# Top-32 attention by subtraction, an fp16 split of the first MLP matmul, destinations on GpSimd, and a new sequence of the block

## The chip, the cores and the metric

One core of a Trainium2 chip runs the whole program. The metric is device microseconds of that core. The engines are TensorE (PE; PEld is its weight load), VectorE (DVE), ScalarE (ACT), GpSimd (POOL) and SyncE (SP), which issues most transfers. Each takes its instructions in the order written and waits where a semaphore has not been reached.

## The reference

A gated cross-attention layer with a long convolution and an MLP, then a mixture of experts (MoE). B = 32 sequences of T = 128 tokens with D = 128 features; G = 77 context rows; H = 4 heads; K_TOP = 32; 8 experts, 2 for a token.

```python
scores = jnp.einsum('bthd,bghd->bhtg', Q, K) / np.sqrt(DH).astype(np.float32)
topv, topi = jax.lax.top_k(scores, K_TOP)
probs = jax.nn.softmax(topv, axis=-1)
attn = jnp.zeros_like(scores).at[bi, hi, ti, topi].set(probs)
attn_mean = attn.mean(axis=1)
c_t = jnp.einsum('btg,bgd->btd', attn_mean, V)
x = layernorm(x_text, g_norm_in, b_norm_in)
x = x * (1.0 + mod_gate * scale_in) + mod_gate * shift_in   # from c_t @ W_film_in
y = s4d(x, ...)                                             # convolution over T
y = y * (1.0 + mod_gate * scale_out) + mod_gate * shift_out # from c_t @ W_film_out
xt = x_text + y
h = layernorm(xt, g_ffn, b_ffn)
h = jax.nn.gelu(h @ W1 + b1, approximate=False) @ W2 + b2
xt = layernorm(xt + h, g_norm_out, b_norm_out)
```

The outer function adds tanh(g_xattn) times this to x, normalizes, routes every token to its two best of 8 experts (W1 to 512 features, relu, W2 back) and adds the weighted sum times tanh(g_ffn).

## The kernel before

**Attention** takes GROUP = 4 sequences a pass, N = 8 passes. Passes 0, 1 and 7 are written out; 2 to 6 are a hardware loop (`steps_of`), in which `apart` puts a small memset or addition between some instructions. In a pass each engine works on three passes at once: statistics and normalization of the next, top-k of this one, and what follows the weights of the one before. VectorE (`dve_a`) does the statistics of the next pass, then for each head four rounds of MAX8 (`top`, 8 values) and MATCH_REPLACE8 (they become PICKED in `left`) for four sequences. After the first round `neg_max` lets ScalarE compute `P = exp(S - max)` of all 77 scores (`exp_a`, L417). One round into the next head `select_a` (L408) multiplies P by (left == PICKED) and sums it to `total`. At the end `share_a` (L424, L426) makes 1/total times the mask; GpSimd multiplies all of P by it (`weights_a`, L434, 128x1232); TensorE sums heads by matmuls with the identity (`attnT_a`, L445); then AT, cT, CT, the film matmuls (L477), FO and the rows of the film parameters on ScalarE, and `xin_a` on GpSimd.

**Tail and convolution.** After the last pass the share and the weights are followed by the same chain once more. ScalarE has there `rev_high` (L600) and the scaled copy `W1g` of the MLP's first weights (L1669). 384 matmuls of the convolution follow.

**The block** is a skewed pipeline of STEPS = 11 steps over the 8 groups of 512 tokens, with an order written out by hand for each engine (`pe_step`, `act_step`, `dve_step`, `pool_step`). Step i runs the MLP of group i, the last normalization of group i-1, the routing of group i-2 and, on GpSimd, the indirect scatters of the 8 row blocks of group i-3 into expert lists in memory (`rows`, L914). GpSimd also computes 1/sqrt(variance) for three normalizations a step (`norm_factors`: `pow` L695, multiply L697). From step 5 to 10 each step also does 8 tiles of 128 tokens of one expert (`tile`): TensorE turns the rows (L1077), `up_c` in fp16 high and low parts (L1099 to L1106), relu on ScalarE (L1126), the low part on VectorE (L1130), `down_c` (L1116 to L1119), the result to SBUF on VectorE (L1138), and an indirect scatter on GpSimd (L1144). Where a result row goes is `dest`, one VectorE operation a tile (`dest_c`, L1091), whose operands came with the tile. 23 tiles remain after the last step. The MLP's first matmul is fp32 (`up_b`, L745) of `W1g` with `hT`, which ScalarE copies from PSUM (`tr1ev_b`, L739); four chunks of 128 features.

In names, `Y`, `TOEP` and `FO` are large buffers whose parts hold other tensors at other times.

## Time and profile before

| what | value |
|---|---|
| median of 3 runs | 656.19 us (654.6 to 656.67) |
| the profiled execution's own time | 653.95 us |
| its span | 652.1 us |
| mean granted TensorE clock | 0.836 |
| busy: PE, DVE, ACT, POOL | 457.6 (70%), 486.5 (75%), 277.7 (43%), 354.3 (54%) us |

| stage | us from the start | PE | DVE | ACT | POOL busy us |
|---|---|---|---|---|---|
| loads, first statistics, kernel | 0 to 47.6 | 11.0 | 33.5 | 22.4 | 38.9 |
| attention passes 0 to 4 | to 195.2 | 103.3 | 140.7 | 63.3 | 84.0 |
| attention pass 5 | to 223.8 | 19.1 | 27.7 | 12.5 | 16.5 |
| attention passes 6, 7 | to 277.4 | 38.8 | 53.2 | 23.2 | 23.3 |
| tail of attention | to 300.5 | 16.8 | 7.8 | 6.2 | 6.2 |
| convolution | to 322.7 | 22.1 | 2.1 | 2.4 | 10.1 |
| block, steps without tiles | to 417.9 | 61.6 | 70.3 | 53.6 | 51.3 |
| block, steps with tiles | to 572.7 | 134.4 | 108.0 | 72.5 | 102.0 |
| 23 last tiles | to 624.0 | 49.5 | 25.1 | 21.7 | 20.1 |
| sums of tiles, stores | to 652.1 | 0.9 | 18.0 | 0.0 | 1.9 |

An engine that is busy for nearly all of a stage sets its length. Where none is, an order of waits through several does, and the busy times say only who has room. Issuing and waiting are not busy time.

### The profile page before, as it was taken

The page shows a single profiled execution, that of the slowest core. Times are in us where ns is not written, and L with a number is a line of the kernel's source. Part 1 is how long each engine was busy: PE and PEld are TensorE (multiplying, and loading weights), DVE is VectorE, ACT ScalarE, POOL GpSimd, SP SyncE. Part 2 cuts the span into 40 slices and gives each one's busy share as a digit, 9 for nine tenths or more (in the row PEclk, how much of TensorE's full clock was granted, in tenths as well). Part 3 has the DMA queues.
Part 4 walks back from the last instruction along what each step waited for, and adds up shares of the span by engine and source line. Part 5 has one row for each costly group of instructions (what it writes and reads, how often), then busy time and mean ns, then how long its engine had stood idle before and what let it go on. Part 6 is the DMA issues. An engine that isn't in the chain of part 4 may idle for free.

```text
span 652.1 us, 14465 instructions
## 1 busy us (share of the span) xinstructions
PE 457.6 (70%) x3710; PEld 339.8 (52%) x3710; DVE 486.5 (75%) x2923; ACT 277.7 (43%) x658; POOL 354.3 (54%) x438
## 2 busy tenths in 40 slices
PE   0426387968668486687755587798988987899930
PEld 0315374654526354346734465486767866777720
DVE  7948999999999999931247778776767777544448
ACT  5704343635335263421066455556353544344400
POOL 5999173564837453226334447657575775734420
PEclk9997567878777787976578897999999987999975
DMA  4000028438080000000160001212211222422146
GB/s 140 23 1 3 13 20 154 87 66 152 0 152 7 0 0 1 1 0 5 47 241 1 0 13 38 66 38 72 59 54 55 75 67 63 117 58 59 43 154 253
DMA packets 58741, 39.13 MB, mean 60 GB/s; under 512 B 40184, under 2 KB 52536, under 8 KB 58424
## 3 DMA queue, kind: packets, MB, share of 16 engines
q1 hardware_dynamic: 52912, 28.27, 17.8%
q0 software_dynamic: 4320, 8.92, 4.1%
q10 hardware_dynamic: 1448, 1.19, 0.7%
q8 instruction: 31, 0.51, 0.3%
q14 instruction: 30, 0.25, 0.1%
HBM read 26.22 MB, written 12.14 MB: 59 GB/s over the span
## 4 chain that ended last, share of the span: by engine, by line
DVE 37%; PE 31%; POOL 14%; issue 10%; ACT 4%; DMA 2%; DVEq 0%; POOLq 0%; SPq 0%; ACTq 0%
DVE top L388 9%; DVE left_odd L392 7%; DVE Y L392 6%; PE PS L1116 5%; PE PS L767 4%; PE PS L1104 3%; POOL rs L695 3%; POOL TOEP L1545 3%; DVE Y L408 3%; DVE X L1153 3%; PE PS L1099 3%; PE PS L1106 2%; POOL XS L914 2%; PE PS L1117 2%; PE PS L1105 2%
## 5 line engine op out<-in xcount | busy, mean ns | idle before, releaser
L1144 POOL DMA_INDIRECT YP<-TOEP x71 | 69.1, 974 | 64.2 <-DVE TOEP L1091 28.5
L1130 DVE SCALAR_TENSOR_TENSOR TOEP<-PS,TOEP 128x512 f16<-128x512 f32 x71 | 48.9, 689 | 61.5 <-ACT TOEP L1126 61.5
L445 PE MATMUL PS<-ident,Y 128*77 128x128 f32 x256 | 45.4, 359 | 47.1 <-POOL Y L434 47.1
L914 POOL DMA_INDIRECT XS<-XIN x64 | 62.9, 983 | 24.8 <-issue 19.5
L445 PEld LDWEIGHTS PS<-ident,Y 128*77 128x77 f32 x256 | 43.9, 210 | 49.3 <-issue 43.8
L1126 ACT ACTIVATE TOEP<-PS 128x512 f16<-128x512 f32 x71 | 42.3, 596 | 59.5 <-PE PS L1106 58.7
L1106 PE MATMUL PS<-TOEP 128*128 128x128 f16 x284 | 61.6, 231 | 0.0
L1104 PE MATMUL PS<-TOEP 128*128 128x128 f16 x284 | 61.1, 230 | 0.0
L1105 PE MATMUL PS<-TOEP 128*128 128x128 f16 x284 | 60.1, 226 | 0.0
L1116 PE MATMUL PS<-TOEP 128*128 x284 | 55.2, 275 | 6.3 <-DVE TOEP L1138 3.8
L695 POOL TENSOR_TENSOR rs<-mv,mhalf 128x4 f32<-128x4 f32 x24 | 34.1, 1422 | 38.4 <-DVE mv L687 34.5
L392 DVE MATCH_REPLACE8 Y<-top,Y 128x77 f32<-128x77 f32 x256 | 53.8, 218 | 0.0
L388 DVE MAX8 top<-Y 128x8 f32<-128x77 f32 x320 | 51.8, 220 | 0.0
L1117 PE MATMUL PS<-TOEP 128*128 x284 | 50.8, 219 | 0.0
L417 ACT ACTIVATE Y<-Y,neg_max 128x77 f32<-128x77 f32 x128 | 35.2, 348 | 29.1 <-DVE neg_max L395 29.0
L286 ACT ACTIVATE xl<-X,rs 128x128 f32 (+1 forms) x32 | 13.2, 481 | 76.5 <-POOL rs L272 45.0
L1085 ACT ACTIVATE TOEP<-PS 128x256 f16<-128x256 f16 x71 | 27.0, 381 | 40.9 <-PE PS L1077 39.4
L477 PE MATMUL PS<-WF,CT 128*128 128x512 f32 x64 | 44.2, 779 | 0.0
L392 DVE MATCH_REPLACE8 left_odd<-top,left_odd 128x77 f32<-128x77 f32 x192 | 40.3, 217 | 0.0
L767 PE MATMUL PS<-W,TOEP 128*128 128x128 f32 x256 | 37.1, 311 | 0.0
L1116 PEld LDWEIGHTS PS<-TOEP 128*128 128x128 f16 x284 | 27.7, 98 | 17.4 <-issue 9.1
L767 PEld LDWEIGHTS PS<-W,TOEP 128*128 128x128 f32 x256 | 35.2, 223 | 2.2 <-issue 2.2
(279 smaller groups left out, 1376.1 us busy)
## 6 DMA issues: line engine op xcount, KB each, us to landing
TOEP<-kpad SPq DMA_DIRECT2D x8, 1024.0 KB, 8.9
TOEP<-XS SPq DMA_DIRECT2D x71, 65.0 KB
TOEP<-in_E SPq DMA_DIRECT2D x2, 2048.0 KB, 10.9
FO<-YP SPq DMA_DIRECT2D x8, 512.0 KB, 6.7
X<-in_x SPq DMA_DIRECT2D x8, 256.0 KB, 6.5
out<-X SPq DMA_DIRECT2D x8, 256.0 KB, 3.0
YP<-TOEP POOLq DMA_INDIRECT x71, 2.3
XS<-XIN POOLq DMA_INDIRECT x64, 2.3
```

Of the source, the lines that this page charges most:

```text
L388: nc.vector.max(top[:, r, j, :], src).then_inc(st.max_done, 1)
L392: nc.vector.match_replace(l[:, j, :], top[:, r, j, :], src, PICKED).then_inc(repl_done, 1)
L445: last = nc.tensor.matmul(PS[0:G, 3, j * T:(j + 1) * T], A[:, h, j, :], ident[:, :], start=h == 0, stop=h == H - 1)
L695: nc.gpsimd.tensor_tensor(rst[:, 1, :], mvt[:, :, 1], mhalf[:, :], ALU.pow).then_inc(signal, 1)
L767: last = nc.tensor.matmul(o, hid[:, c, j * T:(j + 1) * T], W2[:, c, :], start=False, stop=c == CH - 1, skip_group_check=True)
L914: nc.gpsimd.indirect_dma_start(out=XS.ap(), out_offset=bass.IndirectOffsetOnAxis(ap=slots[:, s, n:n + 1], axis=0), in_=xrow[:, s, n % GROU ...
L1104: nc.tensor.matmul(o, w[0], x[0], start=False, stop=False, skip_group_check=True)
L1105: nc.tensor.matmul(o, w[0], x[1], start=False, stop=False, skip_group_check=True)
L1106: last = nc.tensor.matmul(o, w[1], x[0], start=False, stop=c == CH - 1, skip_group_check=True)
L1116: nc.tensor.matmul(o, h[0], E2s[:, bass.ds(e, 1), c, :], start=c == 0, stop=False, skip_group_check=True)
L1117: nc.tensor.matmul(o[:, D:], h[1], E2s[:, bass.ds(e, 1), c, 0:D], start=False, stop=c == CH - 1, skip_group_check=True)
L1144: nc.gpsimd.indirect_dma_start(out=YP.ap(), out_offset=bass.IndirectOffsetOnAxis(ap=dest[:, j:j + 1], axis=0), in_=ys[:, j % YS_RING, :], ...
```

## The change

**Top-k by subtraction.** `select_a` is gone. Four `left` buffers hold the remaining scores of the four heads, two of them in the space of `W1g` and `W2` (so W2 is loaded after the last use, by SP, and `W1g` is written later). ScalarE computes the exponentials of what was *not* picked (`dropped_a`, in place in `left`, 16 of 128x77 a pass; PICKED gives 0) and of the 32 picked values (`chosen_a`, 16 of 128x32). GpSimd subtracts the former from P (`drop_a`, 4 of 128x308), which leaves P at the picked places. VectorE sums the 32 picked exponentials in one TENSOR_REDUCE (`share_a`), which now stands in the next pass after two rounds of head 0. `weights_a` moves to the next GpSimd pass. The hardware loop and its small extra instructions are gone: eight passes are written out. The orders of all four engines in a pass are new.

**MLP.** `hT` and the scaled W1 are kept as fp16 high and low parts; `up_b` makes three fp16 products a chunk. Added: `hlow_b` on VectorE, `w1_high` on ScalarE, `w1_low` on VectorE; gelu divides by M_UP = 64.

**Destinations.** `dest_c` is a GpSimd `tensor_scalar`; it stands in `begin_gps` (two) and in front of each scatter of a tile (`tile_gps`).

**Sequence of a block step.** Rewritten on all engines. TensorE: `begin_pe` right behind `up_b(0,1)`, `tr1_b` and `up_b(2,3)` behind tile 2. ScalarE: `n3_b` first. VectorE: slots first, `xt_add_b` behind tile 2, `xt2_stats_b` behind tile 6. GpSimd: as in the diff.

```diff
         left = [scratch(GROUP * G).rearrange("p (j g) -> p j g", j=GROUP),
                 sb("left_odd", [128, GROUP, G])]
-        top = sb("top", [128, ROUNDS, GROUP, 8])
+        W1g = sb("W1g", [D, HID])
+        left += [w[:, 0:GG].rearrange("p (j g) -> p j g", j=GROUP)
+                 for w in (W1g[:, :], W2[:, :, :].rearrange("p c d -> p (c d)"))]
+        heads = FO[:, B - GROUP:B, :].rearrange("p j d -> p (j d)")
+        chosen = heads[:, 0:H * GROUP * K_TOP].rearrange("p (h j n) -> p h j n", h=H, j=GROUP)
+        top = heads[:, H * GROUP * K_TOP:2 * H * GROUP * K_TOP].rearrange("p (s r j n) -> p s r j n", s=H, r=ROUNDS, j=GROUP)
...
-                    if h:
-                        select_a(eng, i, h - 1)
-            eng.sem_clear(st.max_done)
-
-        def select_a(eng, i, h):
-            wait(eng, st.exp_done, i, PER["exp"], (h + 1) * GROUP)
-            eng.wait_ge(repl_done_of[h % 2], ROUNDS * GROUP)
-            apart(eng, i)
-            for j in range(GROUP):
-                p = P[:, h, j, :]
-                nc.vector.scalar_tensor_tensor(out=p, in0=left[h % 2][:, j, :], scalar=PICKED, in1=p, op0=ALU.is_equal,
-                                               op1=ALU.mult, accum_out=total[:, h, j:j + 1]).then_inc(st.sel_done, 1)
-            eng.sem_clear(repl_done_of[h % 2])
...
+        def topk_a(eng, i, h, r):
+            l, best = left[h], top[:, h]
+            if r == 0:
+                wait(eng, st.S_ready, i, H, h + 1)
+                wait(eng, st.top_exp, i, PER["exp"], (h + 1 - H) * GROUP)
+            for j in range(GROUP):
+                if r:
+                    eng.wait_ge(st.repl_done, (r - 1) * GROUP + j + 1)
+                src = l[:, j, :] if r else S[:, h, j, :]
+                nc.vector.max(best[:, r, j, :], src).then_inc(st.max_done, 1)
+            if r == 0:
+                wait(eng, st.dropped, i, H, h + 1 - H)
+            for j in range(GROUP):
+                eng.wait_ge(st.max_done, r * GROUP + j + 1)
+                src = l[:, j, :] if r else S[:, h, j, :]
+                nc.vector.match_replace(l[:, j, :], best[:, r, j, :], src, PICKED).then_inc(
+                    st.repl_done if r < ROUNDS - 1 else st.picked, 1)
+            if r == 0:
+                nc.vector.tensor_scalar(neg_max[:, h, :], best[:, 0, :, 0], -1.0, None, ALU.mult).then_inc(st.neg_done, 1)
+            if r == ROUNDS - 1:
+                eng.sem_clear(st.max_done)
+                eng.sem_clear(st.repl_done)
...
+        def dropped_a(eng, i, h):
+            wait(eng, st.neg_done, i, H, h + 1)
+            wait(eng, st.picked, i, PER["exp"], (h + 1) * GROUP)
+            l = left[h]
+            for j in range(GROUP):
+                nc.scalar.activation(l[:, j, :], l[:, j, :], ACT.Exp,
+                                     bias=neg_max[:, h, j:j + 1]).then_inc(st.left_exp, 1)
+        def chosen_a(eng, i, h):
+            wait(eng, st.neg_done, i, H, h + 1)
+            wait(eng, st.picked, i, PER["exp"], (h + 1) * GROUP)
+            wait(eng, st.share_done, i, PER["share"], 1 - PER["share"])
+            for j in range(GROUP):
+                nc.scalar.activation(chosen[:, h, j, :].rearrange("p (r n) -> p r n", r=ROUNDS), top[:, h, :, j, :],
+                                     ACT.Exp, bias=neg_max[:, h, j:j + 1]).then_inc(st.top_exp, 1)
+        def drop_a(eng, i, h):
+            wait(eng, st.left_exp, i, PER["exp"], (h + 1) * GROUP)
+            wait(eng, st.exp_done, i, PER["exp"], (h + 1) * GROUP)
+            nc.gpsimd.tensor_tensor(P[:, h, :, :], P[:, h, :, :], left[h][:, :, :],
+                                    ALU.subtract).then_inc(st.dropped, 1)
+
         def share_a(eng, i):
-            wait(eng, st.sel_done, i, PER["exp"], H * GROUP)
+            wait(eng, st.top_exp, i, PER["exp"], H * GROUP)
+            nc.vector.tensor_reduce(total[:, :, :].rearrange("p h j -> p (h j)"),
+                                    chosen.rearrange("p h j n -> p (h j) n"), AX.X,
+                                    ALU.add).then_inc(st.share_done, 1)
+            wait(eng, st.share_done, i, PER["share"], 1)
...
         def dve_a(eng, i, has_prev, has_next):
+            topk_a(eng, i, 0, 0)
+            topk_a(eng, i, 0, 1)
+            if has_prev:
+                share_a(eng, i - 1)
+            topk_a(eng, i, 0, 2)
+            if has_next:
+                bias_a(eng, i + 1)
+            topk_a(eng, i, 0, 3)
             if has_next:
                 stats_a(eng, i + 1)
-                bias_a(eng, i + 1)
-            topk_a(eng, i, 0)
-            topk_a(eng, i, 1)
-            topk_a(eng, i, 2)
-            topk_a(eng, i, 3)
-            select_a(eng, i, H - 1)
-            share_a(eng, i)
+            topk_a(eng, i, 1, 0)
...
         def pool_a(eng, i, has_prev, has_next):
+            if has_prev:
+                drop_a(eng, i - 1, H - 1)
+                weights_a(eng, i - 1)
+            xb_a(eng, i)
             if has_next:
                 rstd_a(eng, i + 1)
+            v_a(eng, i)
+            drop_a(eng, i, 0)
+            drop_a(eng, i, 1)
+            if has_next:
                 affine_a(eng, i + 1)
-            v_a(eng, i)
             if has_prev:
                 xin_a(eng, i - 1)
-            weights_a(eng, i)
-            xb_a(eng, i)
+            drop_a(eng, i, 2)
...
+        def hlow_b(eng, i):
+            wait(eng, st2.tr1ev, i, 1, 1)
+            nc.vector.tensor_tensor(hT[:, 1, :], PS[:, 0, :], hT[:, 0, :], ALU.subtract).then_inc(st2.hlow, 1)
         def up_b(eng, i, cs):
-            wait(eng, st2.tr1ev, i, 1, 1)
+            wait(eng, st2.hlow, i, 1, 1)
             for c in cs:
                 wait(eng, st2.act, i, CH, c - 1)
-                nc.tensor.matmul(PS[:, 1 + c % 2, :], W1g[:, c * 128:(c + 1) * 128], hT[:, :], start=True,
-                                 stop=True).then_inc(st2.up, 1)
+                w = [W1p[:, k, c * 128:(c + 1) * 128] for k in range(2)]
+                nc.tensor.matmul(PS[:, 1 + c % 2, :], w[0], hT[:, 0, :], start=True, stop=False)
+                nc.tensor.matmul(PS[:, 1 + c % 2, :], w[0], hT[:, 1, :], start=False, stop=False)
+                nc.tensor.matmul(PS[:, 1 + c % 2, :], w[1], hT[:, 0, :], start=False, stop=True).then_inc(st2.up, 1)
...
-            nc.vector.scalar_tensor_tensor(out=dest[:, j:j + 1], in0=x[:, 1:2], scalar=expert_of[:, j:j + 1], in1=x[:, 0:1],
-                                           op0=ALU.is_equal, op1=ALU.add).then_inc(st3.dest_ready, 1)
+            nc.gpsimd.tensor_scalar(dest[:, j:j + 1], x[:, 1:2], expert_of[:, j:j + 1], x[:, 0:1], ALU.is_equal,
+                                    ALU.add).then_inc(st3.dest_ready, 1)
...
+        def begin_gps(eng, g):
+            first = LISTS[g][0]
+            eng.wait_ge(st3.list_ready, 3 * g)
             dest_c(eng, first)
             dest_c(eng, first + 1)
-            low_c(eng, first)
-        def tile_dve(eng, g, n):
+        def tile_gps(eng, g, n):
             j, end = LISTS[g][0] + n, LISTS[g][1]
             if j + 2 < end:
                 dest_c(eng, j + 2)
+            scatter_c(eng, j)
...
-            rows(0, 1, 2, 3)
+            if g is not None:
+                begin_gps(eng, g)
+            rows(0, 1, 2)
             tile(0)
-            rows(4)
+            rows(3, 4, 5, 6, 7)
             tile(1)
+            tile(2)
+            if 1 <= i <= N:
+                norm_factors(eng, i - 1, mv3, rs3, st2.s3, st2.r3, st2.n3)
+            tile(3)
+            tile(4)
             if i + 2 < N:
                 norm_factors(eng, i + 2, mv1, rs1, st2.s1, st2.r1, st2.n1)
-            rows(5, 6, 7)
-            tile(2)
-            tile(3)
-            tile(4)
             tile(5)
             if i < N:
                 norm_factors(eng, i, mv2, rs2, st2.s2, st2.r2, st2.n2)
-            if 1 <= i <= N:
-                norm_factors(eng, i - 1, mv3, rs3, st2.s3, st2.r3, st2.n3)
...
+            dropped_a(act, N - 1, H - 1)
+            chosen_a(act, N - 1, H - 1)
             for g in range(4):
                 rev_high(act, g)
-            act.wait_ge(st.loads_mlp, 16 * 7)
-            nc.scalar.activation(W1g[:, :], W1[:, :], ACT.Copy, scale=g_ffn[:, :]).then_inc(st2.prep_act, 1)
+            w1_high(act)
```

The instructions on VectorE in an attention pass, before: the end of head 1 and the start of head 2, with the selection of head 1 (L408).

```order
L392 MATCH_REPLACE left_odd<-top,left_odd 128x77 x4
L399 ISA
L388 MAX top<-Y 128x8 x4
L392 MATCH_REPLACE Y<-top,Y 128x77 x4
L395 TENSOR_SCALAR neg_max<-top 128x4
L408 SCALAR_TENSOR_TENSOR Y,total<-left_odd,Y 128x77 x4
L410 ISA
L388 MAX top<-Y 128x8 x4
```

After: head 0 of a pass. TENSOR_REDUCE, RECIPROCAL and TENSOR_TENSOR are the share of the pass before.

```order
L387 TENSOR_SCALAR neg_max<-FO 128x4
L378 MAX FO<-Y 128x8 x4
L384 MATCH_REPLACE Y<-FO,Y 128x77 x4
L426 TENSOR_REDUCE total<-FO 128x16
L431 RECIPROCAL share<-total 128x16
L433 TENSOR_TENSOR share<-share,text_w 128x16
L378 MAX FO<-Y 128x8 x4
L384 MATCH_REPLACE Y<-FO,Y 128x77 x4
```

The selection between rounds is gone, and the share stands between the second and third round of the next pass.

GpSimd in block step i = 5, the first with tiles, before (L914 scatters token rows, L1144 a tile's results):

```order
L914 DMA XS<-XIN 34816x130 x4
L1144 DMA YP<-TOEP 10368x128
L914 DMA XS<-XIN 34816x130
L1144 DMA YP<-TOEP 10368x128
L695 TENSOR_TENSOR rs<-mv,mhalf 128x4
L697 TENSOR_TENSOR rs<-mv,rs 128x4
L914 DMA XS<-XIN 34816x130 x3
L1144 DMA YP<-TOEP 10368x128 x4
L695 TENSOR_TENSOR rs<-mv,mhalf 128x4
```

After, the same step (L1139 is a destination, L962 scatters token rows, L1192 a tile's results, L724 and L726 are a normalization's factors):

```order
L1139 TENSOR_SCALAR TOEP<-TOEP 128x1 x2
L962 DMA XS<-XIN 34816x130 x3
L1139 TENSOR_SCALAR TOEP<-TOEP 128x1
L1192 DMA YP<-TOEP 10368x128
L962 DMA XS<-XIN 34816x130 x5
L1139 TENSOR_SCALAR TOEP<-TOEP 128x1
L1192 DMA YP<-TOEP 10368x128
L1139 TENSOR_SCALAR TOEP<-TOEP 128x1
L1192 DMA YP<-TOEP 10368x128
L724 TENSOR_TENSOR rs<-mv,mhalf 128x4
```

Destinations stand before the rows and between tiles; five row scatters follow the first tile in one run.

ScalarE at the end of attention, before (L600 is `rev_high`):

```order
L485 ACTIVATE FO<-PS 128x256
L600 ACTIVATE XIN<-PS 128x512 x4
L1669 ACTIVATE W1g<-W,g_ffn 128x512
L600 ACTIVATE XIN<-PS 128x512 x2
L452 ACTIVATE AT<-PS 77x512
L600 ACTIVATE XIN<-PS 128x512
```

After (L406 is `dropped_a`, L414 `chosen_a`, both of the last head):

```order
L397 ACTIVATE Y<-Y,neg_max 128x77 x4
L406 ACTIVATE W<-W,neg_max 128x77 x4
L414 ACTIVATE FO<-FO,neg_max 128x32 x4
L627 ACTIVATE XIN<-PS 128x512 x4
L786 ACTIVATE g_up<-g_ffn 128x1
L788 ACTIVATE W1g<-W,g_up 128x512
L627 ACTIVATE XIN<-PS 128x512 x2
L460 ACTIVATE AT<-PS 77x512
```

Eight exponentials of the last head stand ahead of the copies of the reversal.

## Rows read from the trace of the kernel before

**Rows 1.** Windows: length, busy us (instructions) of PE, PEld, DVE, ACT, POOL; clock, DMA.

```profile
195.20:223.80 28.60, 19.12 (x104) 13.84 (x104) 27.72 (x249) 12.47 (x38) 16.50 (x24) 0.80 0.01 4
417.90:572.70 154.80, 134.43 (x1375) 107.64 (x1376) 108.01 (x474) 72.52 (x158) 101.99 (x112) 0.96 0.24 68
```

**Rows 2.** Timeline, VectorE, sixth pass of attention: start us, length us, engine, line, operation.

```profile
198.35 0.15 DVE L395 TENSOR_SCALAR neg_max<-top 128x4 f32<-128x4 f32 x1
203.99 0.16 DVE L395 TENSOR_SCALAR neg_max<-top 128x4 f32<-128x4 f32 x1
210.39 0.15 DVE L395 TENSOR_SCALAR neg_max<-top 128x4 f32<-128x4 f32 x1
222.54 0.25 DVE L424 RECIPROCAL share<-total 128x16 f32<-128x16 f32 x1
223.63 0.06 DVE L221 MEMSET idle<- 1x1 f32 x1 [0.53 <-issue]
223.75 0.87 DVE L235 BATCH_NORM_STATS2 stats<-X 128x6 f32 x4
```

**Rows 3.** Timeline, VectorE: statistics that open the first and sixth pass.

```profile
47.62 0.87 DVE L235 BATCH_NORM_STATS2 stats<-X 128x6 f32<-128x128 f32 x4
195.17 0.87 DVE L235 BATCH_NORM_STATS2 stats<-X 128x6 f32 x4
```

**Rows 4.** Groups by line and form: busy us, mean ns | idle before, releaser.

```profile
L745 PE MATMUL PS<-xlT,W1g 128*128 128x512 f32 x64 | 33.7, 653 | 2.8 <-ACT TOEP L752 1.9 <-ACT xlT L739 0.8
L417 ACT ACTIVATE Y<-Y,neg_max 128x77 f32<-128x77 f32 x128 | 35.2, 348 | 29.1 <-DVE neg_max L395 29.0
L1138 DVE TENSOR_REDUCE TOEP<-PS 128x128 f32<-128x256 f32 x71 | 29.5, 415 | 2.7 <-PE PS L1119 2.7
L1099 PE MATMUL PS<-AT,CT 128*128 128x512 f16 x71 | 28.5, 402 | 6.1 <-issue 5.1 <-ACT TOEP L1085 0.5 <-DVE TOEP L1130 0.4
L434 POOL TENSOR_TENSOR Y<-Y,share 128x1232 f32<-128x1232 f32 x8 | 18.1, 2257 | 22.7 <-DVE share L426 22.7
L1091 DVE SCALAR_TENSOR_TENSOR TOEP<-TOEP 128x1 int32<-128x1 f32 x71 | 14.5, 212 | 0.2
L697 POOL TENSOR_TENSOR rs<-mv,rs 128x4 f32<-128x4 f32 x24 | 6.7, 280 | 1.9
```

**Rows 5.** Chain in order of time, attention's end: start us, length us, what.

```profile
277.41 0.40 DVE Y L408 x4
283.20 4.19 PE PS L445 x32
```

**Rows 6.** Timeline, TensorE: the same two matmuls in attention's second and sixth pass.

```profile
99.99 2.07 PE L477 MATMUL PS<-WF,CT 128*128 128x512 f32 x2
210.41 1.13 PE L477 MATMUL PS<-WF,CT 128*128 128x512 f32 x2
```

**Rows 7.** Timeline, VectorE and GpSimd together at 346 us.

```profile
345.84 4.42 DVE L1168 SCALAR_TENSOR_TENSOR TOEP<-TOEP 128x4096 f16<-128x4096 f32 x1
345.96 5.17 POOL L695 TENSOR_TENSOR rs<-mv,mhalf 128x4 f32<-128x4 f32 x1 [9.87 <-DVE mv L687]
```

**Rows 8.** Chain in order of time, the block's first turn of a tile.

```profile
417.90 0.30 PE PS L1077 x2
```

**Rows 9.** Timeline, TensorE, block: routing matmuls of the sixth and tenth step.

```profile
440.33 1.03 PE L842 MATMUL PS<-RW,QT 128*128 128x8 f32 x8
543.95 1.03 PE L842 MATMUL PS<-RW,QT 128*128 128x8 f32 x8
```

**Rows 10.** Timeline, GpSimd, block: start us, length us, [idle before, releaser].

```profile
394.61 1.03 POOL L914 DMA_INDIRECT XS<-XIN  x1 [0.54 <-issue]
551.52 0.95 POOL L914 DMA_INDIRECT XS<-XIN  x1 [2.63 <-DVE XIN L905]
552.78 0.96 POOL L914 DMA_INDIRECT XS<-XIN  x1 [0.30 <-issue]
571.72 0.96 POOL L1144 DMA_INDIRECT YP<-TOEP  x1 [0.65 <-DVE TOEP L1091]
```

More of the change, by code:

```diff
@@ L210, in build @@
         st = type("Sems", (), S_)
[L211 removed]
         def sl(i):
             return bass.ds(i * GROUP, GROUP)
[L217 to L226 removed]
         PER = dict(stats=GROUP, rstd=8, norm=GROUP, pool=7, tr=1, trev=1, bias=1, qkv=3, qkvev=3, scores=H,
[L230 removed]
+                   S=H, neg=H, exp=H * GROUP, share=3, weights=1, attnT=1, attnTev=1, cT=1, cTev=1, film=GROUP, fo=GROUP, xin=2, fi=GROUP)
         def mean_var(eng, src, mvt, signal):
@@ L431, in weights_a @@
         def weights_a(eng, i):
-            wait(eng, st.share_done, i, 2, 2)
+            wait(eng, st.share_done, i, PER["share"], PER["share"])
+            wait(eng, st.dropped, i, H, H)
             wait(eng, st.attnT, i, 1, 0)
@@ L1259, in tile @@
                     tile_act(eng, g, n)
+            if 2 <= i < N + 2:
+                n3_b(eng, i - 2)
+            if g is not None:
+                begin_act(eng, g)
+            tile(0)
             if i + 1 < N:
                 n1_b(eng, i + 1)
+            tile(1)
             if i < N:
```

209 lines of the change are left out of this document (108 added, 101 removed).

## The prediction

> **What bounds the kernel now.** I read the busy time by stage first, then the instructions in order of time where a stage's limit changes hands, then the groups for durations. The profiled span starts at 0 and falls into attention (47.6 to 277.4 us), its tail and the convolution (to 322.7), the block (to 572.7) and 23 last tiles. In the sixth attention pass VectorE works 27.7 of 28.6 us while every other engine has 9 us or more to spare [rows 1]: what leaves VectorE there leaves the time, until another engine or a chain through several takes over. From the first tile on it is mixed: in 154.8 us TensorE is busy 134.4, VectorE 108.0 and GpSimd 102.0 [rows 1]. But GpSimd's number hides its issue: scatters that wait for nothing still start 1.26 us apart, 0.30 of it idle [rows 10]. With 0.30 beside each of its 112 instructions GpSimd is taken for 102.0 + 33.6 = 135.6 us, as long as TensorE. That is the fact on which the second half of this prediction turns.
>
> **Part 1, attention: the selection leaves VectorE.** From one neg_max to the next is 5.64 us where a head has no selection inside and 6.40 us where one is [rows 2], so a selection of four costs 0.76 us, and four of them 3.04 us a pass. The whole pass is 223.75 - 195.17 = 28.58 us [rows 2, 3]. In place of the selections comes one reduction of 512 elements a row in the share; the nearest reduction has 256 and takes 0.415 us [rows 4], so 0.42 to 0.83, and I take 0.68. The share's chain of small steps no longer stands at the pass's end, where a loop issue gap of 0.53 us and a memset of 0.06 [rows 2] go with the unrolling; I count 0.5. The pass becomes 28.58 - 3.04 + 0.68 - 0.5 = 25.7, say 25.8 us.
>
> Summed: the eight passes of before run from 47.62 [rows 3] to the last selection at 277.41 [rows 5], 229.8 us, the early ones longer (29.4 us in the mean of the first six, which is (223.75 - 47.62)/6), because VectorE waits there for ScalarE's exponentials before it may select. That wait has no successor on VectorE in its own pass. The new passes: the first without share and without that wait 24.4, the second 25.8 plus about 0.9 for a share that comes a little late behind ScalarE's one-off work on the convolution kernel, five of 25.8, the last without statistics 23.8: 203.9 us. **Gain 25.9 us.**
>
> What must hide it. ScalarE gets 16 exponentials of 77 (128 of them take 35.2 us, 0.275 each [rows 4], so 4.4 us) and 16 of 32 elements (at most as much; I take 3.4): 7.8 us on top of 12.5 busy in a step [rows 1], 20 of 25.8. GpSimd gets four subtractions of 308 elements. Between a 4-element operation at 0.28 us and a 1,232-element one at 2.26 [rows 4] a straight line gives 0.77; I take 0.77 to 0.95, at most 3.8 us on 16.5 [rows 1], 20.3 of 25.8. Both fit by 5 us. Tighter is the circle that the new places close: weights wait for the last head's `dropped` and for the share, then come the transposes, AT, cT, CT, the film matmuls, FO and FI, `xin`, and behind `xin` on the same GpSimd queue `drop_a` of heads two and three, which hold up the next weights. Following its members by their durations I get 25.4 us, barely below the 25.8 of VectorE. I take it as just hidden; this is where the forecast is thinnest.
>
> A price could still come from the two engines disturbing each other. GpSimd works 16.5 of the sixth pass's 28.6 us [rows 1], and the rounds of a head there don't vary with it: 5.64 us a head [rows 2]. By this row the subtractions cost VectorE nothing. By a full block of VectorE for each of 32 subtractions of 0.95 us the sum would be 30 us higher. The Trainium skill, "SBUF — State Buffer", section "SBUF: two separate sides", would expect the second: the pair of ports that VectorE and GpSimd share is an exclusive lock for a whole instruction, taken also by a VectorE operation with two inputs in SBUF against a GpSimd operation that reads it, and match_replace has two. By that rule match_replace would already stall in the sixth pass, which the heads don't show. I go by the row and keep the other as rival 5.
>
> **Part 2, the tail.** Before, the last pass's transposes start at 283.20, 5.8 us after the last selection's start [rows 5]. Now the last head's four `left` and four `chosen` exponentials stand on ScalarE ahead of the sum and ahead of the reversal copies. Eight times 0.275 is 2.2 us [rows 4]; nothing covers them, as VectorE is empty then. **Loss 2.1 us** (0 to 3). Convolution: no edit. W2's late load lies behind 40 us of other work, the two halves of W1 behind the convolution: zero; if the low half came late it would cost its one operation, about 0.7 us.
>
> **Part 3, the MLP's first matmul.** Each of eight steps ran 8 matmul passes (64 recorded) of 0.653 us, 5.2 us [rows 4]; now 12 fp16 matmuls of the same 512 columns. The nearest row is 0.402 us [rows 4], which is an average over stretches with the slow rate; halved it is what the full rate would give. So 2.4 to 4.8 us a step, TensorE gains 0.4 to 2.8, I take 1.0. From the sixth step on GpSimd is the longer one, so it gives nothing there; in the first five steps the path goes through GpSimd's norms and VectorE. `hlow_b` adds one 512-element subtraction to VectorE, which has 47 of 155 us free. Taken as zero on the path.
>
> **Part 4, destinations on GpSimd.** 71 destinations leave VectorE at 0.212 us [rows 4]; 48 of them fall in the six tile steps. On GpSimd one such `tensor_scalar` of one column isn't in the trace. Below: VectorE's 0.21. Above: the small 128x4 operation is 0.28, and after such an operation the next scatter started 0.54 us later and not 0.30 [rows 10], so 0.28 + 0.24 = 0.52, or more if this form is dear. I take 0.45 with its issue. 48 x 0.45 = 21.6, and GpSimd's 135.6 becomes 157.2 us against the 154.8 that the stage takes now (417.90 [rows 8] to the end of the last scatter at 571.72 + 0.96 [rows 10]). **GpSimd becomes the bound, loss 2.4 us.** The last 23 tiles run at 2.3 us each on TensorE (52 us of the stage table by 23); GpSimd needs 1.26 + 0.45 there: zero.
>
> **Part 5, the new sequence.** Before, slots stood behind `xt_add`, and a norm split the row scatters; GpSimd waited 2.63 us for VectorE ahead of a step's first scatter [rows 10]. In the new order slots come first on VectorE and the eight row scatters of the fifth step make one run. The first tile then starts earlier, 0 to 5 us; I take 2.5, since in the sixth step GpSimd's own destinations delay its row scatters again. Between steps the routing period was (543.95 - 440.33)/4 = 25.9 us [rows 9]; GpSimd's 157.2 over six steps is 26.2, so the steps as such don't shorten. **Gain 2.5, which cancels part 4.**
>
> **Sum**, on the profiled run's own time: 653.95 - 25.9 + 2.1 + 2.4 - 2.5 = 630.05, so **630 us**. The run lies 2.24 us below the median of three, 656.19; I don't add these, as a median near the profiled run is as likely, and the range covers it.
>
> **Rivals.**
> 1. *TensorE is the bound of the tile steps and the new order opens it.* If destinations hide in waits of GpSimd like the 2.63 us one, TensorE's 134.4 us less 3 for fp16, plus the same 16 us of list and routing idle, ends the stage 8 to 10 us earlier: about 620. For it: six such waits a stage. Against: the row gap of 0.30, which is not waiting.
> 2. *A destination is dear on GpSimd.* At 0.85 instead of 0.45, 48 of them cost 19 us more: 649. For it: integer output and two scalar operands from memory, no such row. Against: 0.28 for 128x4 [rows 4].
> 3. *The dropped heads arrive late.* VectorE then waits in round 0 for `dropped` of the previous pass, and the circle, at 27 to 28 us, sets the pass: 8 us to 15 us of the gain are lost, 640 to 645. The change then does in attention only half of what it says.
> 4. *Other side: the circle doesn't close at all.* Two film matmuls take 1.13 us in the sixth pass and 2.07 in the second, near the ratio of TensorE's two clock levels of 2.4 and 1.2 GHz [rows 6]. At that rate throughout the matmuls in the circle take about 7 us more than I counted, 25.4 becomes 32; it decides from 28.6 us a pass on, and at 30 gives 653.95 + 8 = 662. Against: VectorE would then leave gaps, and TensorE has 9 us free in a pass.
> 5. *Subtractions block VectorE.* For it: a long VectorE operation of 4.42 us, beside which a GpSimd `pow` of 128x4 lasts 5.17 us, so one can hold up the other [rows 7]. If each subtraction held VectorE for its whole length: 32 x 0.95 = 30 us, 660. Against: the heads of the sixth pass, as in part 1.
>
> **Chances.** Forecast 0.60; rival 1 0.15; rival 2 0.08; rival 3 0.09; rival 4 0.06; rival 5 0.02. The forecast's own range is 624 to 636: the tail's 0 to 3, the first tile's 0 to 5, destinations at 0.21 to 0.52. The range to hold 8 in 10 takes in rival 1 below and rival 3 above, 615 to 646; rivals 2, 4, 5 stay out. A measurement of this kernel can tell about 0.3%, 2 us, from no change: rivals 4 and 5 are slower (0.08), the rest faster (0.91), 0.01 between.
>
> **What would show it.** In attention: statistics 25.8 us apart; no wait of VectorE for `dropped`; transposes after the weights by 5.5 to 6 us, and the last ones 2 us later after the last match_replace than before. If that period is 27 or more and VectorE shows idle time ended by GpSimd, part 1's circle was mis-sized. In the block: the first turn 2.5 us sooner after the convolution; GpSimd's destination a group at 0.2 to 0.3 us; in tile steps GpSimd without waits and TensorE with them. If GpSimd waits for VectorE or TensorE in every step and the period falls below 25 us, part 4 is wrong in its bound. A destination above 0.5 us is rival 2.

## The result and the profile after

The changed kernel takes 647.27 us in the median of 4 runs (645.96 to 647.82) against 656.1 us for the kernel before in the same comparison: a ratio of 0.9866, interval 0.9843 to 0.9889, 1.3% faster. The forecast was 630, range 615 to 646. The direction was right, the gain was a third of what was forecast. The profiled execution took 647.82 us with a span of 646.1, so between the two traces the difference is 6.0 us.

By stages, the profiled spans against the prediction's terms:

| stretch | before | after | change | forecast |
|---|---|---|---|---|
| attention, first round to last match_replace (before: first statistics of the pass to the last selection) | 47.62 to 277.41 | 47.71 to 268.06 | -9.4 | -25.9 |
| tail, from there to the first matmul of the convolution | 23.1 | 24.9 | +1.8 | +2.1 |
| convolution's first matmul to the last tile's last matmul | 325.1 | 326.6 | +1.5 | -0.1 |
| rest | 26.5 | 26.5 | 0 | 0 |

The profiled execution missed the forecast by 17.8 us (647.82 - 630.05), and 16.5 of them are in the first line. The page's summary shows the work in its new places, and one number less than promised: VectorE's busy time fell by 7 us only, from 486.5 to 479.4.

```profile
PE 445.0 (69%) x3742; PEld 334.3 (52%) x3742; DVE 479.4 (74%) x2568; ACT 333.7 (52%) x915; POOL 411.1 (64%) x526
```

Windows of the changed kernel, columns as in [rows 1]: the sixth attention pass from statistics to statistics, and the block from the first turn of a tile to the last tiles.

```profile
197.06:224.62 27.56, 18.91 (x106) 13.56 (x105) 27.49 (x209) 19.57 (x70) 19.23 (x24) 0.81 0.02 6
405.00:571.90 166.90, 142.59 (x1458) 115.10 (x1458) 109.44 (x444) 78.13 (x170) 129.81 (x164) 0.94 0.23 65
```

In the block, a stage that starts 12.9 us earlier and ends 0.8 us earlier, GpSimd is busy 129.8 us and not 102.0. In the pass, ScalarE's 19.6 and GpSimd's 19.2 us are what the prediction had (20 and 20.3). VectorE does fewer instructions, 209 and not 249, and is still busy for the whole pass, which lasts 27.56 us and not 25.8. What takes the time is in the timeline of VectorE in that pass:

```profile
197.06 0.86 DVE L227 BATCH_NORM_STATS2 stats<-X 128x6 f32<-128x128 f32 x4
199.53 0.16 DVE L387 TENSOR_SCALAR neg_max<-FO 128x4 f32<-128x4 f32 x1
205.17 1.08 DVE L387 TENSOR_SCALAR neg_max<-FO 128x4 f32<-128x4 f32 x1
211.73 0.97 DVE L387 TENSOR_SCALAR neg_max<-FO 128x4 f32<-128x4 f32 x1
218.18 0.15 DVE L387 TENSOR_SCALAR neg_max<-FO 128x4 f32<-128x4 f32 x1
222.12 1.19 DVE L299 TENSOR_SCALAR bias_rows<-ctx_mask 97x308 bf16<-97x308 uint8 x1
224.62 0.86 DVE L227 BATCH_NORM_STATS2 stats<-X 128x6 f32<-128x128 f32 x4
```

and of GpSimd beside it:

```profile
204.15 1.27 POOL L344 TENSOR_TENSOR V<-V_next,ones 77x512 f32<-77x512 f32 x1 [2.20 <-PE PS L467]
205.38 0.84 POOL L420 TENSOR_TENSOR Y<-Y 128x308 f32<-128x308 f32 x1
206.26 0.84 POOL L420 TENSOR_TENSOR Y<-Y,left_odd 128x308 f32<-128x308 f32 x1
...
211.41 1.27 POOL L292 TENSOR_TENSOR XIN<-tmp,row_params 128x512 f32<-128x512 f32 x1
...
220.88 2.25 POOL L442 TENSOR_TENSOR Y<-Y,share 128x1232 f32<-128x1232 f32 x1 [1.07 <-DVE share L433]
```

The two tables are to be read against each other. Start plus length: neg_max of head 1 ends at 206.25, at the seam between two subtractions (206.22 and 206.26). That of head 2 ends at 212.70, the GpSimd addition at 212.68. The bias begins at 222.12, in the middle of the weights, which end at 223.13, and ends 0.18 after them. A `neg_max` of four elements takes 0.15 us when GpSimd is idle; what it waits for GpSimd shows as its own length and not as idle time. The three of [rows 2] in the kernel before took 0.15 to 0.16 us.

Groups of the changed kernel, columns as in [rows 4]:

```profile
L387 DVE TENSOR_SCALAR neg_max<-FO 128x4 f32<-128x4 f32 x32 | 16.8, 525 | 0.0
L299 DVE TENSOR_SCALAR bias_rows<-ctx_mask 97x308 bf16<-97x308 uint8 x8 | 10.6, 1321 | 0.0
L426 DVE TENSOR_REDUCE total<-FO 128x16 f32<-128x512 f32 x8 | 5.4, 679 | 4.9 <-ACT FO L414 4.9
L420 POOL TENSOR_TENSOR Y<-Y,W1g 128x308 f32<-128x308 f32 x8 | 6.7, 838 | 0.2 <-ACT W1g L406 0.2
L414 ACT ACTIVATE FO<-FO,neg_max 128x32 f32<-128x32 f32 x128 | 30.4, 314 | 40.8 <-DVE Y L384 37.9 <-issue 2.9
L779 PE MATMUL PS<-xlT,W1g 128*128 128x512 f16 x32 | 13.3, 417 | 1.6 <-DVE xlT L772 1.6
L1139 POOL TENSOR_SCALAR TOEP<-TOEP 128x1 int32<-128x1 f32 x71 | 28.0, 397 | 4.1 <-DMA TOEP<-XS 1.4
```

The reduction takes 0.68 us and a subtraction 0.84, as taken. An fp16 matmul of the MLP takes 0.417 us, so 12 of them 5.0 us against 5.2 for 8 in fp32: TensorE gains 0.2 us a step and not 1.0. A destination takes 0.40 us in the mean, above the 0.28 of the nearest row: 66 of the 71 took 0.35 to 0.43, and five took 0.48 to 0.93, all of them beside a VectorE TENSOR_TENSOR. Between scatters with a destination ahead GpSimd needs 1.65 us, 0.39 more than without (forecast 0.45):

```profile
558.42 0.38 POOL L1139 TENSOR_SCALAR TOEP<-TOEP 128x1 int32<-128x1 f32 x1
558.97 1.06 POOL L1192 DMA_INDIRECT YP<-TOEP  x1 [0.16 <-POOL TOEP L1139]
560.08 0.37 POOL L1139 TENSOR_SCALAR TOEP<-TOEP 128x1 int32<-128x1 f32 x1
560.62 1.06 POOL L1192 DMA_INDIRECT YP<-TOEP  x1 [0.17 <-POOL TOEP L1139]
```

In the block the first turn comes 112.0 us after the convolution's first matmul (405.0 - 293.0), before 117.4 (417.9 - 300.5): 5.4 us earlier. In TensorE's timeline the first turn and the routings of steps 5 and 9 stand at

```profile
405.03 0.28 PE L1125 MATMUL PS<-ident,TOEP 128*128 128x128 f16 x2 [1.78 <-DMA TOEP<-XS]
...
432.74 1.06 PE L890 MATMUL PS<-RW,QT 128*128 128x8 f32 x8 [0.46 <-ACT QT L865]
...
537.01 1.82 PE L890 MATMUL PS<-RW,QT 128*128 128x8 f32 x8
```

Step 5 takes back what was gained: 27.7 us from first turn to routing against 22.4 (440.33 - 417.90). Its first row scatter, at 410.24, waited 3.20 us for VectorE's slots, and the scatters of the tiles stand behind the rows on GpSimd. The later steps have a mean of (537.01 - 432.74)/4 = 26.1 us, before 25.9 [rows 9]. In all nine profiles with the new sequence the first turn stands 112.1 to 115.7 us behind the convolution's first matmul, in the four with the old one 117.0 to 117.6, so that it comes earlier is the sequence's doing, by 4 us in the mean.

### The profile page after: what moved, and what is told of

The parts are those of the page before. It is cut to its first block, busy times and chain, and to the rows that moved or that the text cites. A ratio compares the mean times of both kernels' runs of the same rounds, so it can differ in the third digit from the quotient of the medians.

```text
span 646.1 us, 14244 instructions
## 1 busy us (share of the span) xinstructions
PE 445.0 (69%) x3742; PEld 334.3 (52%) x3742; DVE 479.4 (74%) x2568; ACT 333.7 (52%) x915; POOL 411.1 (64%) x526
## 4 chain that ended last, share of the span: by engine, by line
DVE 36%; POOL 22%; PE 20%; issue 12%; ACT 5%; DMA 3%; POOLq 0%; SPq 0%; DVEq 0%; ACTq 0%
DVE FO L378 8%; POOL YP L1192 7%; POOL XS L962 5%; PE PS L815 3%; DVE left_odd L384 3%; DVE W L384 3%; DVE W1g L384 3%; DVE Y L384 3%; POOL TOEP L1606 3%; DVE X L1201 3%; POOL TOEP L1139 3%; POOL rs L724 2%; PE PS L485 2%; DVE neg_max L387 2%; DVE bias_rows L299 1%
## 5 line engine op out<-in xcount | busy, mean ns | idle before, releaser
L1192 POOL DMA_INDIRECT YP<-TOEP x71 | 74.8, 1053 | 28.9 <-DVE TOEP L1186 17.5
L962 POOL DMA_INDIRECT XS<-XIN x64 | 64.5, 1008 | 25.8 <-issue 17.6
L1164 PE MATMUL PS<-TOEP 128*128 x284 | 57.3, 282 | 13.6 <-DVE TOEP L1186 13.0
L724 POOL TENSOR_TENSOR rs<-mv,mhalf 128x4 f32<-128x4 f32 x24 | 33.5, 1394 | 36.5 <-DVE mv L716 34.4
L1165 PE MATMUL PS<-TOEP 128*128 x284 | 52.7, 224 | 0.0
L414 ACT ACTIVATE FO<-FO,neg_max 128x32 f32<-128x32 f32 x128 | 30.4, 314 | 40.8 <-DVE Y L384 37.9
L485 PE MATMUL PS<-WF,CT 128*128 128x512 f32 x64 | 41.6, 736 | 0.0
L1186 DVE TENSOR_REDUCE TOEP<-PS 128x128 f32<-128x256 f32 x71 | 29.6, 416 | 10.5 <-PE PS L1167 5.4
L378 DVE MAX8 FO<-Y 128x8 f32<-128x77 f32 x224 | 36.4, 222 | 0.0
L815 PE MATMUL PS<-W,TOEP 128*128 128x128 f32 x256 | 33.8, 295 | 0.0
L815 PEld LDWEIGHTS PS<-W,TOEP 128*128 128x128 f32 x256 | 32.3, 208 | 2.2 <-issue 2.2
L1152 PEld LDWEIGHTS PS<-TOEP 128*128 x284 | 28.0, 99 | 7.2 <-issue 0.3
```

The source lines that it names most:

```text
L378: nc.vector.max(best[:, r, j, :], src).then_inc(st.max_done, 1)
L485: nc.tensor.matmul(PS[:, bank_of[j], :], CT[:, j * T:(j + 1) * T], WF[:, :], start=False, stop=True).then_inc(st.film, 1)
L815: last = nc.tensor.matmul(o, hid[:, c, j * T:(j + 1) * T], W2[:, c, :], start=False, stop=c == CH - 1, skip_group_check=True)
L962: nc.gpsimd.indirect_dma_start(out=XS.ap(), out_offset=bass.IndirectOffsetOnAxis(ap=slots[:, s, n:n + 1], axis=0), in_=xrow[:, s, n % GROU ...
L1152: nc.tensor.matmul(o, w[0], x[0], start=False, stop=False, skip_group_check=True)
L1164: nc.tensor.matmul(o, h[0], E2s[:, bass.ds(e, 1), c, :], start=c == 0, stop=False, skip_group_check=True)
```

## The experiments

Each time stands beside the kernel before on the same chip; the kernel before moves by 2 us from chip to chip (medians 654.8 to 657.0), so ratios compare better than times. For the changed kernel it is 0.9866.

### neg_max by a reduction

```diff
-                nc.vector.tensor_scalar(neg_max[:, h, :], best[:, 0, :, 0], -1.0, None, ALU.mult).then_inc(st.neg_done, 1)
+                nc.vector.tensor_reduce(neg_max[:, h, :], best[:, 0, :, 0:1], AX.X, ALU.max, negate=True).then_inc(st.neg_done, 1)
```

> neg_max is made by a TENSOR_REDUCE with a negated result and not by a TENSOR_SCALAR; all else is the changed kernel (647.3 us). Theory A: VectorE's TENSOR_SCALAR from SBUF to SBUF waits until the GpSimd instruction in progress ends; the 32 neg_max of attention take 16.8 us there where 32 x 0.15 = 4.8 would do. Then neg_max takes 0.15 to 0.25 us everywhere, the steady pass falls from 27.6 to 25.8 us, attention ends 10 to 12 us sooner, the kernel takes 635 to 638. Theory B: the circle through weights, TensorE, ScalarE and GpSimd sets the pass, and the long neg_max is only where VectorE's wait shows: the pass stays 27.6 us, VectorE shows idle time before its round 0 or before the share, the kernel takes 647. A mixture would show as a pass between.

Measured: 643.67 us, ratio 0.9791 (0.9739 to 0.9843). The waiting is gone altogether:

```profile
L387 DVE TENSOR_REDUCE neg_max<-FO 128x4 f32<-128x4 f32 x32 | 4.7, 148 | 0.0
```

12 us of waits in neg_max went, and the kernel gained 5. VectorE's timeline at the starts of three passes and at one share says why:

```profile
165.34 0.86 DVE L227 BATCH_NORM_STATS2 stats<-X 128x6 f32<-128x128 f32 x4
191.15 0.86 DVE L227 BATCH_NORM_STATS2 stats<-X 128x6 f32<-128x128 f32 x4
214.09 0.69 DVE L426 TENSOR_REDUCE total<-FO 128x16 f32<-128x512 f32 x1 [2.04 <-ACT FO L414]
219.84 0.85 DVE L227 BATCH_NORM_STATS2 stats<-X 128x6 f32<-128x128 f32 x4
```

One pass takes 25.81 us, the forecast's 25.8 by chance only, as a bias of 1.19 us, 0.9 above its own length, is in it; the next takes 28.69, with 2.04 us of waiting for ScalarE's `chosen` of the pass before and a bias of 1.94 us. Theory A is right on the mechanism; that its 12 us come off one for one is wrong. Theory B's circle appears in every second or third pass as soon as VectorE is faster: ScalarE reaches that `chosen` late because it waited 0.86 and 0.66 us for TensorE's film products (L485) ahead of it. The last pass also waits 4.1 us for ScalarE in the tail, 2 more than before.

### bias_rows moved, alone and with the reduction

```diff
             topk_a(eng, i, 0, 2)
-            if has_next:
-                bias_a(eng, i + 1)
...
             topk_a(eng, i, 1, 1)
+            if has_next:
+                bias_a(eng, i + 1)
             topk_a(eng, i, 1, 2)
```

With the reduction:

> As the last, and the TENSOR_SCALAR bias_rows (10.3 us for 7, with 0.3 each where nothing is in its way) stands after two rounds of head 1, where GpSimd idles for 2 us in the steady passes. Theory A: 4 to 7 us less than the run before, 630 to 633, and a steady pass of 24.9 to 25.4. Theory B: no further gain. If the circle through four engines comes next, at my 25.4 us a pass, the gain stops at about 2 us and VectorE shows waits for ScalarE or GpSimd.

Measured: 629.38 us, ratio 0.9574 (0.9546 to 0.9602). Attention's last match_replace ends at 250.65, 17.4 us before that of the changed kernel. Bias takes

```profile
L299 DVE TENSOR_SCALAR bias_rows<-ctx_mask 97x308 bf16<-97x308 uint8 x8 | 2.5, 314 | 0.0
```

The instruction moves by three rounds and the statistics. Alone:

> The changed kernel with bias_rows alone moved behind two rounds of head 1 (neg_max stays a TENSOR_SCALAR). Bias took 10.3 us in all there, 2.2 where it was moved; neg_max keeps its waits, though VectorE's shift against GpSimd may move them. By the waits for GpSimd alone: 6 to 8 us off, 639 to 641. If what the two edits gave together (18 us against 3.6 for the reduction alone) is mostly the place of bias_rows as such (TensorE's next scores wait for it), it takes 631 to 636.

Measured: 636.34 us, ratio 0.9716 (0.9686 to 0.9745), 1.5% under the changed kernel. That is between the two expectations: 10 us less than the changed kernel. Its bias lasts 0.31 us each, 8.1 us less in all, and its neg_max 11.9 us in all, down from 16.8, as the two engines now meet at other points.

The traces decide between the theories. In each of them attention, from the first MAX8 to the last match_replace, is split into what neg_max lasts above 0.15 us and bias_rows above 0.31 us ("held"), VectorE's idle time, and the rest, in us:

| kernel | length | held | idle | rest |
|---|---|---|---|---|
| changed kernel | 220.3 | 20.1 | 2.8 | 197.4 |
| reduction | 213.9 | 8.8 | 7.4 | 197.7 |
| bias_rows moved | 208.5 | 7.1 | 3.3 | 198.1 |
| both | 202.9 | 0.1 | 5.1 | 197.7 |
| subtraction on one column | 218.7 | 17.6 | 3.7 | 197.5 |
| both, destinations, share later (below) | 198.3 | 0.0 | 0.8 | 197.6 |

The rest stays within 1 us: holding and idle time account for all of attention's differences. The place of bias_rows as such gives nothing. Attention ends 6.6 us sooner by the reduction, 11.8 by the move and 17.4 by both, about their sum. The medians give 5, 10 and 19 us (0.9866 to 0.9574, of 656); that both together seem to give 4 more than their sum is within the intervals.

Why the new place is better is not that GpSimd pauses there. In these two runs bias_rows stands beside GpSimd's `pow` of 128x4 in eight of fourteen passes and still lasts 0.30 to 0.32 us. The clearest case is in the last run below (the share a round later), where the `pow`, in the second timeline, was in progress before and after:

```profile
82.72 0.31 DVE L299 TENSOR_SCALAR bias_rows<-ctx_mask 97x308 bf16<-97x308 uint8 x1
```

```profile
82.09 1.04 POOL L258 TENSOR_TENSOR rs<-rs,mhalf 128x4 f32<-128x4 f32 x1
```

### The subtraction cut to one column

```diff
-            nc.gpsimd.tensor_tensor(P[:, h, :, :], P[:, h, :, :], left[h][:, :, :],
+            nc.gpsimd.tensor_tensor(P[:, h, :, 0:1], P[:, h, :, 0:1], left[h][:, :, 0:1],
```

> The changed kernel with the GpSimd subtraction on one of 77 columns (128x4 in place of 128x308), so that P keeps the exponentials that were not picked: this leaves out most of the subtraction's work. By the wait for the GpSimd instructions in progress, the neg_max of head 1, which waited over an addition of 1.27 us and then a subtraction of 0.84, ends 0.6 to 0.8 us sooner in a pass, that of head 2 still lasts 0.98; 3 to 6 us off, 641 to 644. If GpSimd's total work set the pass, its 3.4 us a pass would come off: 620 to 625. If neither, 647.

Measured: 642.07 us, ratio 0.9792 (0.9767 to 0.9817). 5 us off, no more, with 20 us of GpSimd's work gone. The profiled execution, at 646.01 us, was the slowest of the six, and its last share stands where the changed kernel's does, so where the 5 us come from isn't shown. neg_max still waits, for other GpSimd instructions: 16.0 us in 32, and at this place for the addition, by the timelines of VectorE and then of GpSimd:

```profile
209.34 1.10 DVE L387 TENSOR_SCALAR neg_max<-FO 128x4 f32<-128x4 f32 x1
```

```profile
209.15 1.27 POOL L292 TENSOR_TENSOR XIN<-tmp,row_params 128x512 f32<-128x512 f32 x1
```

So the subtraction as such is not the culprit, nor GpSimd's total: it is where a VectorE TENSOR_SCALAR meets a GpSimd instruction on a large tile, be it an addition, a multiplication or a subtraction. On tiles of 128x4 neither the `pow` nor, in this run, the subtraction held one.

### The same reduction in the kernel before

```diff
-                    nc.vector.tensor_scalar(neg_max[:, h, :], top[:, 0, :, 0], -1.0, None,
-                                            ALU.mult).then_inc(st.neg_done, 1)
+                    nc.vector.tensor_reduce(neg_max[:, h, :], top[:, 0, :, 0:1], AX.X, ALU.max,
+                                            negate=True).then_inc(st.neg_done, 1)
```

> The kernel before with its neg_max made by a reduction. There 4 of 32 neg_max lasted 0.35 to 1.03 us, 7.4 us in all. If a TENSOR_SCALAR waits for GpSimd also there, it gains 1 to 3 us: 654 to 656, ratio 0.995 to 0.999. If the reduction itself were faster in some other way, its gain would be as large as in the changed kernel, 4 us or more.

Measured: 656.49 us, ratio 0.9996 (0.9978 to 1.0014): no change. neg_max fell from 7.4 to 4.6 us, but the last share stands at 278.2 us in both traces. My 1 to 3 us missed; what it settles is that the reduction earns nothing by itself. Its profile took 2.6 us longer than that of the kernel before, all of it in the block, where the two execute the same instructions: 327.8 us against 325.1 by the measure of the next table.

### Destinations on VectorE, the fp32 product, the old sequence

Four kernels on the block. Destinations back:

```diff
-            nc.gpsimd.tensor_scalar(dest[:, j:j + 1], x[:, 1:2], expert_of[:, j:j + 1], x[:, 0:1], ALU.is_equal,
-                                    ALU.add).then_inc(st3.dest_ready, 1)
+            nc.vector.scalar_tensor_tensor(out=dest[:, j:j + 1], in0=x[:, 1:2], scalar=expert_of[:, j:j + 1], in1=x[:, 0:1],
+                                           op0=ALU.is_equal, op1=ALU.add).then_inc(st3.dest_ready, 1)
```

> The destinations of tiles are back on VectorE (scalar_tensor_tensor, beside the low part as before the change), all else is the changed kernel. If GpSimd is the bound of the steps with tiles, 48 destinations of 0.37 us and their issue leave the path: 8 x 0.4 = 3 us a step, at least 5 us in all and at most 18: 629 to 642. If TensorE's chain of tiles is the bound there and GpSimd's destinations lie in its waits: within 2 us of 647. VectorE pays 0.21 us a tile.

The fp32 product:

```diff
-                nc.tensor.matmul(PS[:, 1 + c % 2, :], w[0], hT[:, 0, :], start=True, stop=False)
-                nc.tensor.matmul(PS[:, 1 + c % 2, :], w[0], hT[:, 1, :], start=False, stop=False)
-                nc.tensor.matmul(PS[:, 1 + c % 2, :], w[1], hT[:, 0, :], start=False, stop=True).then_inc(st2.up, 1)
+                nc.tensor.matmul(PS[:, 1 + c % 2, :], W1g[:, c * 128:(c + 1) * 128], xlT[:, :], start=True,
+                                 stop=True).then_inc(st2.up, 1)
```

> The MLP's first matmul is one fp32 product again (W1 scaled in fp32, no low parts, no hlow); the order of the block and all else are the changed kernel's. If TensorE is on the path of the steps, 8 steps lose 1 to 2 us each: 655 to 660. If it is hidden behind GpSimd in the tile steps and behind the norms before them: 646 to 649. The missing hlow on VectorE could give back 0.7 us a step in the first five: down to 644.

The block's old sequence, on GpSimd (the other three engines likewise):

```diff
-            rows(0, 1, 2)
+            rows(0, 1, 2, 3)
             tile(0)
-            rows(3, 4, 5, 6, 7)
+            rows(4)
             tile(1)
-            tile(2)
...
+            rows(5, 6, 7)
+            tile(2)
```

> The block's steps are in the order of the kernel before on all four engines (hlow_b behind tile 4 on VectorE, the destinations still on GpSimd, begin_gps ahead of the row scatters); attention, fp16 split and destinations are the changed kernel's. If the new sequence earns the 2.5 us of my part 5, this takes 649 to 650. If what it gains until the first tile (5.2 us in the profile) it gives back in the tile steps, within 2 us of 647. If destinations on GpSimd need the new order to hide, more: 652.

> The same with the destinations on VectorE: attention and the fp16 split alone on the kernel before. If destinations and order are both neutral, 645 to 648, and the time from the convolution's first matmul to the last tile's last matmul is 325 as in the kernel before. If GpSimd was the bound with destinations, it is 2 to 5 us under the run before.

The last column goes from the convolution's first matmul to the start of the last tile's last matmul.

| kernel | median us | ratio (interval) | convolution's start to last tile, us |
|---|---|---|---|
| kernel before | 656.1 | 1 | 325.1 |
| changed kernel | 647.27 | 0.9866 (0.9843 to 0.9889) | 326.6 |
| destinations on VectorE | 644.7 | 0.9827 (0.9784 to 0.9870) | 325.9 |
| fp32 product | 645.47 | 0.9832 (0.9812 to 0.9851) | 326.5 |
| old sequence | 649.51 | 0.9861 (0.9799 to 0.9923) | 332.2 |
| old sequence, destinations on VectorE | 647.75 | 0.9839 (0.9792 to 0.9886) | 329.2 |

The intervals overlap throughout, and the last column is from one profile each. How far one profile can be trusted is seen where kernels share the block's code: five with the new sequence and destinations on GpSimd (the changed kernel and the four experiments above on it) have 326.6, 328.6, 328.7, 325.9 and 327.3 us, a spread of 2.8. The granted clock of the stretch lies between 0.86 and 0.89 in them and is 0.85 in both profiles with the old sequence.

Against that spread: destinations on VectorE with the new sequence have 325.9, 324.4 and 325.0 us (the last two from the runs below), in the mean 325.1 against 327.4. So destinations on GpSimd cost about 2.3 us, more than the 0.7 of the single pair; in the old sequence one pair says 3.0. The new sequence looks 5.6 us better with destinations on GpSimd and 3.3 without, part of which may be the clock. The fp16 split neither costs nor gives anything that shows in the new sequence. In the old one, attention and split alone have 329.2 us, 4.1 and 1.4 above the two profiles of the old block before the change; what of that is the split's stays open, also as `hlow_b` stands there at a place that I chose. The four execute the same attention instructions as the changed kernel, and the shares of their last passes still stand 1 to 4.5 us apart from its own (266.4 to 272.5 us against 270.9), which is as much as the block's parts are worth.

### Three edits together, and the share a round later

> neg_max by reduction, bias_rows after two rounds of head 1, and the destinations on VectorE. Additive: 629.4 less the 2.6 that the destinations gave alone = 627. If that 2.6 was attention varying from run to run (the profile shows 0.7 us in the block), 628 to 630.

Measured: 627.11 us, ratio 0.9553 (0.9526 to 0.9580). The median is the additive one, but the interval overlaps that of the run without the destinations' edit (0.9574), so these times alone don't tell whether they give anything. Then the share:

```diff
             topk_a(eng, i, 0, 1)
+            topk_a(eng, i, 0, 2)
             if has_prev:
                 share_a(eng, i - 1)
-            topk_a(eng, i, 0, 2)
```

> The kernel with all three edits (627.1) and the share one round later, behind the third round of head 0. There VectorE waited for ScalarE's chosen exponentials 0.9 to 1.7 us in most passes. If VectorE is the bound, 4 to 6 us off: 621 to 623. If the circle through the weights is, the later share costs as much as it gives, or 1.4 us a pass more: 627 to 637.

Measured: 623.76 us, ratio 0.9520 (0.9497 to 0.9543), the fastest kernel here, 4.8% under the kernel before and 3.5% under the changed one. A pass is now 24.92 us, and until the last match_replace VectorE waits 0.8 us in all for the chosen exponentials, not at all in the pass shown:

```profile
179.30 0.86 DVE L227 BATCH_NORM_STATS2 stats<-X 128x6 f32<-128x128 f32 x4
...
183.23 0.32 DVE L299 TENSOR_SCALAR bias_rows<-ctx_mask 97x308 bf16<-97x308 uint8 x1
...
204.22 0.87 DVE L227 BATCH_NORM_STATS2 stats<-X 128x6 f32<-128x128 f32 x4
```

The circle, which I had at 25.4 us, closes within 24.9, though the weights start later. In time the last edit gave 0.3% (the ratios' intervals overlap), half of the 4 us that I expected at least.

## Why the prediction was wrong, point by point

**Part 1, the pass of attention, is the step that failed.** "The pass becomes 28.58 - 3.04 + 0.68 - 0.5 = 25.7, say 25.8 us" took every other VectorE instruction at its old length. In the steady pass three of the lengths were not the instruction's own but that of its meeting with GpSimd. Against the plan, the new attention has 12.0 us more in neg_max (16.8 against 32 x 0.15), 5.2 more in bias_rows (10.3 for seven against 7 x 0.73, which is a steady pass's of the kernel before) and 1.9 more of waits for `chosen` in the first passes (1.75 + 1.09, planned 0.9). That is 19.1 in all; the planned pass without waits was 2.7 us too dear over the whole of attention (the share_late run reaches 24.92 a pass), which leaves the missing 16.5. With both holds gone the last four passes take 24.9 to 26.1 us and the total is 629.4 us, where the change alone was forecast at 630. That these agree so well is partly luck: a pass forecast 0.9 us too dear makes up for waits for `chosen` that the forecast didn't have.

The same part weighed the right mechanism and dismissed it. It asked whether GpSimd holds up VectorE, looked at heads, which consist of MAX8 and MATCH_REPLACE8, found 5.64 us whatever GpSimd did, and concluded for all of VectorE. The heads' rounds indeed never wait (in the changed kernel's attention about 370 MATCH_REPLACE8 beside a running GpSimd instruction and 140 without one both take 0.22 us), but the one small instruction between them, and bias_rows, do. The trace of the kernel before had it, in 4 of 32 neg_max (0.35 to 1.03 us) and in bias_rows (0.28 to 1.50 us), which I read as averages. The first of them, in the timelines of VectorE and then of GpSimd of the kernel before, ends at 51.31 with a multiplication (51.29):

```profile
50.28 1.03 DVE L395 TENSOR_SCALAR neg_max<-top 128x4 f32<-128x4 f32 x1
```

```profile
50.02 1.27 POOL L298 TENSOR_TENSOR tmp<-tmp,row_params 128x512 f32<-128x512 f32 x1
```

The Trainium skill, "SBUF — State Buffer", section "Who interferes with whom", names `tensor_scalar` among the operations that can take both ports and `tensor_reduce` as one that never contends on this chip; the run with the reduction agrees with both halves (0.53 us a neg_max against 0.148). The exclusive lock for a whole instruction, which the prediction took from the same page, did not show beside GpSimd instructions on 128x4, as the experiments above have it. I had applied the page to match_replace, which reads one tensor there: its eight values come in an instruction of their own, MATCH_VALUE_LOAD, in the trace.

**What must hide it** was right for the sums (19.6 and 19.2 us busy of 27.6) and for the circle being near.

**Part 2, the tail**, forecast +2.1, measured +1.8: VectorE waits 2.08 us there for the last `chosen`.

**Part 3** was right in being worth nothing on the path; the 1.0 us for TensorE was 0.2, as the fp16 matmuls run at 0.417 us.

**Part 4**, the destination, was sized right with its issue (0.39 against 0.45), and GpSimd is at its limit in stretches. The 0.30 us that I put beside each instruction was too much: by it the changed stage would need 129.8 + 164 x 0.30 = 179 us, and it lasted 166.9. In that stage GpSimd's waits for other engines and the DMA are 11.6 us, against 28.4 before, so it did come close to being the bound. The cost, 2.4 by forecast, is about 2.3 us by the means of eight profiles.

**Part 5** had 2.5 us for the first tile, which came 5.4 earlier; step 5 gave 5.3 of it back. The two parts together were forecast at -0.1 and came to +1.5, which is within the 2.8 us by which profiles of one block differ.

**The rivals.** Rival 5, subtractions that block VectorE, held 0.02 and 30 us. It was half right: GpSimd does block VectorE, in about two neg_max and one bias a pass, but it is not the subtractions as such, which the run with one column shows. Rival 3 had the total nearly (640 to 645) by a mechanism that was not in force: VectorE waited for `chosen` in three places only. Rivals 1, 2 and 4 did not occur; rival 1's own terms give 7.4 us and not 8 to 10 (134.4 - 3 + 16 against 154.8). The range ended at 646, and left the blocking out as its chance was set by one kind of instruction.
